# A transformer tower on eight cores: head maxima from PSUM, class product in halves, later gates

## What was changed

The maxima of a pair of heads are taken together in the even slots: one 512-column maximum for each head straight from its PSUM bank, and then two operations on 128 x 4 values that multiply by the row scales and take the bound. The second class direction stays in its place at the head of the image program; the product of the class values with Wo is split into two halves, one behind the turned tokens of image 0, one behind its first scores, and the class product of one column follows the second half. VectorE applies ln_w and ln_b of image 0 to the turned tokens, as columns, and GpSimd does it later for the class rows alone. The ten spare products ahead of the first keys and scores are dropped. The first turned keys (kt0) come ahead of the first values (v00). Of image 2, 13 of the 16 gates go behind the last scores.

```diff
@@ ClassDirections.tensor(pe, part)
+        if part == 0:
+            self.direction(1)
+        if part == 1:
+            pe.wait_ge(self.directions_ready, 1)
+            for c in range(LC):
+                for which in range(2):
...
+        if part in (1, 2):
+            for c in range((part - 1) * half, part * half):
+                last = mm(psum[7][0:HEADS, 0:DIM], blocks[:, 3, c, :], wt.wo[:, c, :], start=(c == 0), stop=(c == PAIRS - 1))
+        if part == 2:
+            for c in range(PAIRS):
+                last = mm(psum[7][0:HEADS, DIM:DIM + 1], blocks[:, 2, c, :], self.ones[:, :], ...)
+            last.then_inc(self.class_done, 1)
@@ preamble, TensorE
             cls.direction(0)
-            cls.direction(1)
@@ FIRST_FRONT
-               ("u", 1, "dve"), ("rs0", 1, "dve"), ("v00", 1, "dve"), ("kt0", 2, "dve"), ("v01", 3, "dve"),
-               ("kt1", 3, "dve"), ("k10", 4, "act"), ("k11", 5, "act"), ("qt2", 6, "dve"), ("qt3", 6, "dve"),
+               ("u", 1, "dve"), ("rs0", 1, "dve"), ("kt0", 2, "dve"), ("v00", 2, "dve"), ("v01", 3, "dve"),
+               ("kt1", 4, "dve"), ("k10", 5, "act"), ("k11", 5, "act"), ("qt2", 6, "dve"), ("qt3", 6, "dve"),
@@ tables
-SCALE_SLOTS = [(1, 7)] + [(2, 10)] * (BATCHES - 1)
+SCALE_SLOTS = [(1, 7)] + [(3, 10)] * (BATCHES - 1)
+FIRST_AFFINE_SLOT = 7
+CLASS_SLOTS = {0: 2, 2: 3}
 GATE_SLOTS = ... [
-    {13: range(0, 5), 14: range(5, 10), 15: range(10, MI)}, {10: range(0, MI)}]
+    {13: (0,), 14: (1,), 15: (2,), 16: range(3, 7), 17: range(7, 10), 18: range(10, 13), 19: range(13, MI)}, {10: range(0, MI)}]
@@ GpSimd, before the front of an image
-                if slot == AFFINE_SLOT:
+                if slot == AFFINE_SLOT and b.add:
                     wait(pool, s["z_ready"], b, TT, TT)
...
+                    affine(b)
@@ TensorE
-                if b.add == 0 and h == 0:
-                    keep_clock(psum[4], SPARE_SCORES)
...
-                        if b.add == 0:
-                            keep_clock(psum[4], SPARE_XT)
@@ VectorE
             def max_and_bias(b, h):
-                wait(dve, s["scores_ready"], b, HEADS, h + 1)
-                for t in range(TT):
-                    wait(dve, s["nbias_ready"], b, 2 * HEADS, 2 * h + t - 1)
-                    ts(scaled[t][:, :], score_bank(b, h)[:, t * SEQ:(t + 1) * SEQ], nrq[:, t, h:h + 1],
-                       nru[:, t, h:h + 1], ALU.mult, ALU.min,
-                       accum_out=nb[:, t, h:h + 1]).then_inc(s["nbias_ready"], 1)
+                pair = slice(h, h + 2)
+                at.settle()
+                for i in range(2):
+                    wait(dve, s["scores_ready"], b, HEADS, h + i + 1)
+                    at.did(nc.vector.tensor_reduce(top[:, :, i:i + 1],
+                                                   score_bank(b, h + i)[:, :].rearrange("p (t k) -> p t k", t=TT),
+                                                   AX.X, ALU.max))
+                at.settle()
+                at.did(tt(top[:, :, :], top[:, :, :], nrq[:, :, pair], ALU.mult))
+                at.settle()
+                tt(nb[:, :, pair], top[:, :, :], nru[:, :, pair], ALU.min).then_inc(s["nbias_ready"], 4)
...
-                if not last:
+                if not last and slot % 2 == 0:
                     max_and_bias(b, slot)
...
                 if name == "xt":
-                    ins = nc.vector.tensor_copy(xnt[:, :, :].rearrange("p c t -> p (c t)"), bank[:, :])
-                    fs.did(ins)
+                    if b.add:
+                        fs.did(nc.vector.tensor_copy(xnt[:, :, :].rearrange("p c t -> p (c t)"), bank[:, :]))
+                    else:
+                        for c in range(LC):
+                            fs.did(ts(xnt[:, c, :], bank[:, c * SEQ:(c + 1) * SEQ], ln_w[:, c:c + 1], ln_b[:, c:c + 1],
+                                      ALU.mult, ALU.add))
```

More of the change, by code:

```diff
@@ L182, in direction, with tensor @@
         last.then_inc(self.directions_done, 1)
-    def tensor(self, pe):
+    def tensor(self, pe, part):
         mm, psum, wt, blocks = self.nc.tensor.matmul, self.psum, self.wt, self.blocks
[L186 to L206, removed]
-        copy, psum, wt = self.nc.vector.tensor_copy, self.psum, self.wt
[L208 to L215, removed]
@@ L217, in wait_copied @@
-    def wait_copied(self, eng):
-        eng.wait_ge(self.copied, 3)
+        half = PAIRS // 2
+        if part == 0:
[4 more added lines that the diff above has]
+                for which in range(2):
+                    lo = (2 * c + which) * HEADS
+                    last = self.nc.tensor.transpose(psum[1][:, lo:lo + HEADS], self.directions[:, which, c * P:(c + 1) * P],
+                                                    wt.ident[0:HEADS, 0:HEADS])
+            last.then_inc(self.turned, 1)
@@ new lines, in tensor, with scalar @@
+        if part in (1, 2):
[3 more added lines that the diff above has]
+            for c in range(PAIRS):
+                last = mm(psum[7][0:HEADS, DIM:DIM + 1], blocks[:, 2, c, :], self.ones[:, :], start=(c == 0),
+                          stop=(c == PAIRS - 1))
+            last.then_inc(self.class_done, 1)
+    def scalar(self, act, part):
+        if part == 3:
+            act.wait_ge(self.class_done, 1)
+            self.nc.scalar.activation(self.wt.wo[:, :, :], self.wt.wo[:, :, :], ACT.Copy,
+                                      scale=self.wt.unscale[:, 1:2]).then_inc(self.wo_scaled, 1)
@@ new lines, in vector @@
+    def vector(self, dve, part):
+        copy, psum, wt = self.nc.vector.tensor_copy, self.psum, self.wt
+        if part == 0:
+            dve.wait_ge(self.directions_done, 2)
+            copy(self.directions[:, :, :].rearrange("p a n -> p (a n)"), psum[7][0:HEADS, :]).then_inc(self.directions_ready, 1)
+        if part == 1:
+            dve.wait_ge(self.turned, 1)
+            copy(wt.w[:, :, UC:UC + 2 * HEADS],
+                 psum[1][:, 0:2 * LC * HEADS].rearrange("p (c n) -> p c n", c=LC)).then_inc(self.copied, 1)
+        if part == 3:
+            dve.wait_ge(self.class_done, 1)
+            copy(wt.z[:, :], psum[7][0:HEADS, 0:DIM]).then_inc(self.copied, 1)
+            copy(wt.scc[:, :], psum[7][0:HEADS, DIM:DIM + 1]).then_inc(self.copied, 1)
@@ L222, in preamble_program, with wait_copied @@
+    def wait_copied(self, eng, n):
+        eng.wait_ge(self.copied, n)
 def preamble_program(nc, psum, wt, ins, tokens, cls):
@@ L958 @@
                23: (12, 13), 24: (14, 15)}] * (BATCHES - 2) + [
-    {13: range(0, 5), 14: range(5, 10), 15: range(10, MI)}, {10: range(0, MI)}]
+    {13: (0,), 14: (1,), 15: (2,), 16: range(3, 7), 17: range(7, 10), 18: range(10, 13), 19: range(13, MI)}, {10: range(0, MI)}]
 ROWS_FROM = 10
-SPARE_XT, SPARE_SCORES, SPARE_Z2, SPARE_LAST = 5, 5, [2] * (BATCHES - 1) + [3], 12
+SPARE_Z2, SPARE_LAST = [2] * (BATCHES - 1) + [3], 12
 def schedule():
@@ L970, in schedule @@
         order.append(("front", 0, slot))
+        if slot == FIRST_SLOT:
+            order.append(("class", 0, 1))
     for b in range(BATCHES):
@@ L973, in schedule @@
             order.append(("attention", b, slot))
+            if b == 0 and slot in CLASS_SLOTS:
+                order.append(("class", 0, CLASS_SLOTS[slot]))
             if b == BATCHES - 1:
@@ L999, in schedule @@
             order.append(("attention", BATCHES, slot))
-        order += [("back", BATCHES - 2, HEADS + slot), ("back", BATCHES - 1, slot), ("gates", BATCHES - 1, slot),
+        order += [("back", BATCHES - 2, HEADS + slot), ("back", BATCHES - 1, slot),
+                  ("gates", BATCHES - 2, HEADS + slot), ("gates", BATCHES - 1, slot),
                   ("rows", BATCHES - 1, HEADS + slot - ROWS_FROM)]
@@ L1240, in image_program @@
         nru = sb("nru", [P, TT, HEADS])
-        scaled = two("scaled", [P, SEQ])
+        top = sb("top", [P, TT, 2])
         nb = sb("nb", [P, TT, HEADS])
@@ L1290, in images @@
             work = {"attention": attention, "front": front_work, "back": back_work, "pre": pre_work, "gates": gates,
-                    "rows": lambda b, slot: rows(eng, slot), "class": lambda b, slot: directions(eng)}
+                    "rows": lambda b, slot: rows(eng, slot), "class": lambda b, part: directions(eng, part)}
             for kind, image, slot in ORDER:
@@ L1341, in pre_work, with affine @@
                     half_power(rstd[:, :], mv[:, :, 1], s["rstd_ready"])
-                if slot == AFFINE_SLOT:
+                if slot == AFFINE_SLOT and b.add:
                     wait(pool, s["z_ready"], b, TT, TT)
[L1345 to L1349, removed]
+                    affine(b)
+            def affine(b):
+                wn, bnn = (t[:, :].unsqueeze(1).to_broadcast([P, TT, DIM]) for t in (wt.ln_w, wt.ln_b))
+                xv = xn[b.parity][:, :, :]
+                step.did(pool.tensor_tensor(xv, xv, wn, ALU.mult))
+                step.settle()
+                pool.tensor_tensor(xv, xv, bnn, ALU.add).then_inc(s["xn_ready"], 1)
```

(14 more changed lines are left out.)

## What the kernel has to compute

```python
h = tok(...)                                            # 32 x 256 x 256
h = concatenate([cls_tok, h], axis=1)
x = layernorm(h)                                        # attention normalises once more, with ln_w and ln_b
xn = ln_w * (x - mean) / sqrt(var + 1e-05) + ln_b
q, k, v = xn @ Wq, *split(xn @ Wkv)                     # 16 heads of 64
q, k = rmsnorm(q, q_gamma, 8), rmsnorm(k, k_gamma, 8)
h = h + softmax(q @ k.T) @ v @ Wo
s = layernorm(h) @ Win + bin_                           # 64 columns
g = einsum(relu(s[..., None] * W1 + b1), W2) + b2       # 16 inner terms: the gates
h = h + g @ Wout + bout
```

## The kernel as it stood

| measure | before |
|---|---|
| median of 3 runs (lowest to highest) | 369.88 us (368.91 to 370.01) |
| the profiled execution's own time | 368.49 us |
| its span, slowest core (all cores) | 366.7 us (362.7 to 366.7) |
| PE, TensorE matmul: busy share of the span | 84% |
| DVE, VectorE: busy share | 79% |
| ACT, ScalarE: busy share | 65% |
| POOL, GpSimd: busy share | 35% |
| the chain that ended last: PE, DVE, ACT | 47%, 21%, 8% of the span |

### Profiler output for the unedited kernel

One profiled execution on the slowest core, in us unless ns is written; L12 is line 12 of the kernel. 1 busy time (PEld: TensorE's weight loads), 2 busy tenths in 40 slices (PEclk: granted clock), 3 DMA queues, 4 the chain that ended last, 5 costly groups with the idle time before them and its releaser, 6 DMA issues.

```text
span 366.7 us, 8680 instructions; the slowest of 8 cores (362.7 to 366.7 us)
## 1 busy us (share of the span) xinstructions
PE 306.2 (84%) x3189; PEld 225.9 (62%) x3189; DVE 290.0 (79%) x868; ACT 238.8 (65%) x618; POOL 129.1 (35%) x114
## 2 busy tenths in 40 slices
PE   2795479798995899789999878979997999969965
PEld 1795374364663677567677556757775777845632
DVE  6799986644969878987796899798789997876376
ACT  4796462243956878866666888775699885585114
POOL 6599980352290340740343074033305300100020
PEclk9999999997989999999999999999999999988988
DMA  7991022630000000000000000000000000000000
GB/s 174 327 335 59 2 75 73 60 28 1 2 0 2 4 0 2 2 0 4 2 0 2 3 3 0 2 3 29 2 3 1 2 2 3 31 0 2 0 29 30
DMA packets 9105, 11.86 MB, mean 32 GB/s; under 512 B 4820, under 2 KB 7128, under 8 KB 8936
## 3 DMA queue, kind: packets, MB, share of 16 engines
q1 hardware_dynamic: 8920, 11.28, 11.4%
q10 hardware_dynamic: 144, 0.03, 0.0%
HBM read 9.21 MB, written 2.10 MB: 31 GB/s over the span
## 4 chain that ended last, share of the span: by engine, by line
PE 47%; DVE 21%; ACT 8%; issue 5%; POOL 1%; DVEq 0%; ACTq 0%
PE bank L1478 9%; PE bank L1549 6%; PE bank L1439 5%; PE bank L1424 5%; DVE i_pt L1771 4%; DVE i_scaled L1756 4%; PE bank L1501 4%; PE bank L1410 4%; PE bank L1492 3%; DVE i_g L1985 2%; ACT i_pt L1640 2%; PE bank L1122 1%; ACT i_e L1624 1%; DVE i_ss L1909 1%; PE bank L1577 1%
## 5 line engine op out<-in xcount | busy, mean ns | idle before, releaser
L1624 ACT ACTIVATE i_e<-bank,i_nb,i_rq 128x256 f32<-128x256 f32 x128 | 71.3, 569 | 3.7 <-DVE i_scaled L1756 3.6
L1756 DVE TENSOR_SCALAR_CACHE_REDUCE i_scaled<-bank,i_nrq,i_nru 128x256 f32<-128x256 f32 x128 | 64.2, 539 | 1.4 <-PE bank L1410 1.2
L1640 ACT ACTIVATE i_pt<-bank 128x512 f16<-128x512 f32 x64 | 38.6, 604 | 28.6 <-PE bank L1424 28.6
L1771 DVE TENSOR_TENSOR i_pt<-bank,i_pt 128x512 f16<-128x512 f32 x64 | 43.9, 686 | 14.5 <-ACT i_pt L1640 14.5
L1478 PE MATMUL bank<-k_w,i_xnt 128*128 128x512 f16 x192 | 48.9, 394 | 6.6 <-DVE i_xnt L1846 5.3
L1358 POOL TENSOR_TENSOR i_rk<-i_ss,k_half 128x16 f32<-128x16 f32 x8 | 23.3, 2907 | 78.6 <-DVE i_ss L1914 78.6
L1439 PE MATMUL bank<-i_v,i_pt 128*128 128x64 f16 x768 | 33.9, 195 | 20.3 <-DVE i_pt L1771 20.2
L1439 PEld LDWEIGHTS bank<-i_v,i_pt 128*128 128x128 f16 x768 | 27.5, 99 | 35.3 <-DVE i_pt L1771 28.7
L1424 PE MATMUL bank<-k_consts,i_e 128*128 128x128 f32 x256 | 41.0, 283 | 0.0
L1478 PEld LDWEIGHTS bank<-k_w,i_xnt 128*128 128x128 f16 x192 | 18.6, 103 | 26.0 <-ACT i_ce L1688 5.0
L1358 POOL TENSOR_TENSOR i_rq<-i_ss,k_half 128x16 f32<-128x16 f32 x8 | 23.3, 2917 | 28.8 <-DVE i_ss L1858 28.8
(11 more groups left out here) (277 smaller groups left out, 658.8 us busy)
## 6 DMA issues: line engine op xcount, KB each, us to landing
k_w<-wkv SPq DMA_DIRECT2D x2, 1024.0 KB, 12.8
d_w_t<-wqk_t SPq DMA_DIRECT2D x1, 2048.0 KB, 20.4
k_w<-wq SPq DMA_DIRECT2D x1, 1024.0 KB, 9.0
k_wo<-wo SPq DMA_DIRECT2D x1, 1024.0 KB, 23.4
tokens<-turning SPq DMA_DIRECT2D x4, 256.0 KB, 2.1
out<-x_all SPq DMA_DIRECT2D x4, 256.0 KB, 2.1
x_all<-tokens SPq DMA_DIRECT2D x16, 48.0 KB
t_ct<-x SPq DMA_DIRECT2D x1, 512.0 KB, 6.0
```

Of the source, the lines that this page charges most:

```text
L1624: run(e[h % EXP_BUFS][:, t, :], score_bank(b, h)[:, t * SEQ:(t + 1) * SEQ], ACT.Exp, scale=rq[b.parity][:, t, h:h + 1], bias=nb[:, t, h:h ...
L1640: run(pt[h % 2][:, 0, :, :].rearrange("p k q -> p (k q)"), psum[TURN_BANK][:, :], ACT.Copy).then_inc(s["phi_ready"], 1)
L1756: ts(scaled[t][:, :], score_bank(b, h)[:, t * SEQ:(t + 1) * SEQ], nrq[:, t, h:h + 1], nru[:, t, h:h + 1], ALU.mult, ALU.min, accum_out=nb[ ...
L1771: tt(lo, psum[TURN_BANK][:, :], hi, ALU.subtract).then_inc(s["pt_copied"], 1)
```

## A guess before measuring

TensorE and VectorE were taken to bound the images together, busy 31.5 and 30.6 of 35 us. Gains of 5 us (maxima), 2 us (image 0) and 1 us (gates) summed to 8 us: 362 us, range 355 to 368.

## Timing with the edit

Change in run time: +4.3%.

The changed kernel takes 386.14 us (median of 4 runs, 385.05 to 392.05) against 369.44 us before: 1.043 times as long, 95% interval 1.040 to 1.046. It is slower by about 17 us, outside the range of the prediction and on the other side. Executions in which the cores of one die run longer than the other's are left out of ratios; where a clock that falls on single cores is the subject itself, medians of all runs are given.

The account below looks back on a forecast made before the run.

Parts of the forecast that it names:

- The length of the paired maxima, 1.65 us: Even slots: two reductions and two small operations, with their waits, make about 1.65 us, against 1.87 us for two heads before.
- VectorE's saving of 7 us: Maxima of all heads: VectorE saves some 0.2 us per pair, 7 us over 32 pairs.
- The even one gains 0.7 us, where the split often waits for ScalarE anyway: Ahead of the split in even slots: 0.7 us more maxima there, often behind a wait for ScalarE anyway.
- 5 us gained: Placement of the maxima: of 14 us (4% of the span) in the chain, 5 us counted, since TensorE is close behind.
- Image 0, net 2 us: Image 0: 4.5 us from GpSimd's passes and spare products, against about 2.5 us for the class product's second half.
- The 13 gates of image 2 behind the last scores, 1 us: Gates of image 2 leave the crowded last slots for a tail in which TensorE leads: 1 us gained.
- The way to slower that was named: Even head's exponentials wait 0.7 us longer, next scores wait for them; 11 us on half of 32 pairs, near 378 us.
- the 3 us forecast for them: Gains around image 0 (net 2 us) and from the gates of image 2 (1 us), together 3 us.

Follow-up runs that it names:

- head by head: Changed kernel with new maximum, scale and bound per head in its own slot, GpSimd's affine passes of images 2 and 3 behind head 2's bound: 375.17 us, 1.018 of before.

## Afterwards

### Why the prediction was wrong

The main cause: taking the maxima of two heads together in the even slots delays the split of the probabilities there, for which TensorE waits. It costs most in slot 2 of images 1 and 2: TensorE stood still for 3.65 and 3.92 us instead of 1.74 and 1.75, and behind the wait its clock fell from 2.4 to 1.2 GHz, longer on some cores than on others. With the old maxima put back and the rest of the change kept, the kernel took 363.8 us instead of 386.1; with the new maxima alone in the kernel before it took 388.7 instead of 369.

**The length of the paired maxima, 1.65 us, and VectorE's saving of 7 us: right in size.** Where GpSimd stayed away, it is 1.66 us from the first maximum to the split (153.04 to 154.70), and VectorE's busy time fell by 6.5 us, from 290.0 to 283.5. There is some luck in it: two reductions of 0.67 us and two small operations of 0.18 us are 1.70 us before any wait, but the two reductions overlap and take 1.28 us together.

**"The even one gains 0.7 us, where the split often waits for ScalarE anyway", while the odd slot is relieved of 0.93 us, and so 5 us gained: the step that failed.** The evidence given for maxima directly ahead of a split, 0.93 us of them at 154.10 us in the trace before, is itself an even slot: TensorE had begun the scores of heads 2 and 3 at 150.7, so it is the maximum of head 2. ScalarE's half of that split was long done; in the changed kernel it ended at 152.1 us and the split began at 155.30. VectorE was late itself, since the normalisation of the next image's tokens (1.45 us) stands ahead of the maxima in this slot. With GpSimd's passes out of the way, the longer maxima fell straight on TensorE: its waits at the two places were 2.61 and 2.87 us, 0.9 and 1.1 us longer.

The same holds for all 32 pairs together. In the trace before, only 12 of the 32 splits in even slots waited for ScalarE, 7.4 us in all, and half of that in the last two pairs. In the changed kernel two did; in the odd slots 21 did instead of 8, for 17.6 us instead of 7.2 (core 7 against core 0 of before), so 10 of the 30 us that the odd slots were relieved of became waiting for ScalarE. TensorE's waits for the split show what was left of the gain. The first line is from the least disturbed core with the old maxima, the second from the least disturbed core of the changed kernel with GpSimd's passes put later, where the clock stayed up at both places:

```profile
L1461 PE MATMUL bank<-i_v,i_pt 128*128 128x64 f16 x768 | 33.4, 194 | 17.3 <-DVE i_pt L1798 17.2
```

```profile
L1463 PE MATMUL bank<-i_v,i_pt 128*128 128x64 f16 x768 | 33.6, 194 | 25.3 <-DVE i_pt L1804 25.3
```

Added up from the timelines, odd slots fell from 5.0 to 0.7 us and even slots rose from 12.4 to 24.6 us. The difference, 7.9 us lost, is that of the two spans, 367.1 and 359.3 us.

**Not in the sum: GpSimd beside VectorE.** The 0.18 us counted for a small operation holds when it runs alone. The bound of this pair begins 0.07 us behind a GpSimd pass of 1.26 us and takes 1.21 us. The Trainium skill says on the page "SBUF — State Buffer", section "Who interferes with whom", that a VectorE instruction with two SBUF inputs contends with a GpSimd instruction that reads SBUF, that the port pair they share is an exclusive lock, and that issue order decides who blocks. The trace agrees, 155.38 us against 155.36 for the two ends. With GpSimd's passes put later the same operation takes 0.17 us and the kernel 375.3 us. The old maxima read PSUM and took 0.53 us each beside the same passes. The trace before already had such blocks: on its core 0 an operation on 128 x 8 values took 0.82 us beside GpSimd (at 128.82 us) and 0.16 us as a rule, and the second half of the normalisation in slot 2 of images 1 and 2 took 1.13 us instead of 0.41, so 0.7 us of TensorE's old wait there stand behind GpSimd too.

**Not in the sum: TensorE's clock.** The change had been weighed as microseconds of waiting. On core 1 the six key and value products behind the wait took 2.77 us instead of 1.46 and the clock stayed low over the windows from 160 to 167 us. With twelve products that compute nothing ahead of the values, and the split no earlier than in the change, the kernel took 377.0 us instead of 386.1. The Trainium skill says on the page "TensorE: Matmul & The Clock Gate", part 1, that the throttled clock is the default and that activity releases it. The trace of core 1 agrees, with 1.00 granted ahead of the wait and 0.50 behind it.

**Image 0, net 2 us: off by its size.** The sum took 4.5 us for GpSimd's passes and the spare products that go, less 2.5 us for the second half of the class product. On core 5 with the old maxima put back and core 1 of before, the first scores did come 4.5 us earlier (80.7 against 85.2 us), but the scores of slot 2 in image 1 start at 147.8 us against 147.7: all is given back. The class product cost about the 2.5 us that were estimated (timeline of the changed kernel's core 1; 1.90 and 0.54), but the scaling of Wo on ScalarE, which needs that product, moved from 67.9 us into image 0 as well and was not counted. How the loss divides between them was not measured. The rows of both:

```profile
83.61 1.90 PE L200 MATMUL bank<-k_wo,d_blocks 128*16 128x256 f32 x8
...
85.34 0.54 PE L203 MATMUL bank<-d_ones,d_blocks 128*16 128x1 f32 x16
...
90.70 2.03 ACT L211 ACTIVATE k_wo<-k_wo,k_unscale 128x2048 f32<-128x2048 f32 x1
```

**The 13 gates of image 2 behind the last scores, 1 us: too small.** With the old maxima put back, on the same two cores, the pair of slot 2 in image 3 took 7.8 us instead of 8.7, and from the last scores to the end it was 40.9 us (318.4 to 359.3) instead of 43.1 (319.6 to 362.7). Together 3.1 us, so that these two terms come to the 3 us forecast for them by luck: one gave nothing, the other three times its share. No run had the gates alone.

**The way to slower that was named** had the scores wait for later exponentials, over half of the pairs. That wait grew only from 0.4 to 1.3 us. It was instead the values that waited for the split, in the changed kernel mostly at two of the 32 pairs: on its core 1, against core 3 with the old maxima put back, about 14 of 19.3 us up to the last scores come between slots 2 and 6 of images 1 and 2.

What stays open: 11 us lie between the old maxima and both runs in which GpSimd's passes came later, 375.3 us with the pairs and 375.2 us head by head. On the least disturbed cores it is 8 us (367.1 and 367.3 against 359.3). With the pairs these 8 us are the waits added up above, most of them away from the two places. Head by head the waits rose by 3.6 us in odd slots and 2.6 us in even ones: the three new steps take 1.06 us instead of 0.93, and eight small operations were again blocked for 0.6 to 1.13 us. The other 3 to 4 us lie between the least disturbed cores and the slowest, and go with clock that still falls on some cores. What of the 8 us comes from the pairing and what from the new steps themselves, and what of the rest from the clock, no run isolated.

### What to carry to other kernels

Before a row is put down as a gain, find out which turn of the loop it belongs to: when work is moved from odd to even turns, a wait that stands in an even turn gets longer, and the odd turn may only exchange it for a wait for another engine. Here small operations with both inputs in SBUF, 0.16 us alone, took up to 1.21 us beside a GpSimd pass, so a rewrite that turns one read of PSUM into several steps on SBUF is to be checked against GpSimd's timeline. A longer wait of TensorE is priced twice, as delay and as clock, and with eight cores the slowest one pays.

### What the hardware showed unexpectedly

The same wait has three prices. Behind 3.64 to 3.65 us of standing still the granted clock stayed at 1.00 on one core of the kernel with the new maxima alone (10.6 us for the pair), fell for a short while on a core of the changed kernel (0.60 granted, 12.3 us) and for longer on another of the same execution (0.50, 14.1 us, and 1.6 us more in the next pair). Behind 2.61 us it stayed on core 0 and fell on core 4 (0.57) of one execution. Counted over all cores: of 40 waits of 1.74 or 1.75 us at these places none was followed by a lower clock; of eight of 2.02 us five were, of eight of 2.60 or 2.61 us five, of eight of 2.87 or 2.88 us six, and of 32 of 3.64 to 3.92 us all but one. Which core fell changed from run to run, and the metric, the slowest of eight, mostly caught the dearest.
